# Attention scores: exponentials and row maxima taken one PSUM bank at a time, key and query matmuls interleaved

## What was changed

Exponentials and maxima are issued per bank (two heads) in place of per pair of banks, so there are 128 of each, on 512 columns. Each semaphore is counted per bank: a key matmul waits for the exponential of its own bank in the step before, a query matmul for the maxima of its own bank. Where a step holds both kinds, a bank's key matmuls (one row group) alternate with the query matmuls of the other row group; the first step of every second sequence, and the last sequence, keep them apart.

```diff
--- before.py
+++ after.py
@@ -405,7 +405,7 @@
                 for w in range(2 if i else 1):
                     after(sp, a_lo, 2 * i + w + 1)
                     sp.dma_start(stack_dram[w].rearrange("s p n -> p s n"), HL[:, w, :, :]).then_inc(a_sw[w], 16)
-                after(sp, a_sk, 8 * i - 8)
+                after(sp, a_sk, 16 * i - 16)
                 for w in range(2 if i else 1):
                     sp.wait_ge(a_sw[w], 16 * (i + 1))
                     stack_rows(sp, w, i % 2)
@@ -909,10 +909,12 @@
                 act.activation(nmT[:, :], bank[7][:, 0:256], ACT.Copy).then_inc(a_nte, 1)
 
             def exponentials(n, p):
-                after(act, a_sk, 4 * n + p + 1)
                 after(act, a_pv, 2 * n - 1 if p < 2 else 2 * n)
-                act.activation(PT[:, p % 2, 4 * (p // 2):4 * (p // 2) + 4, :].rearrange("p s n -> p (s n)"),
-                               PS[:, 0:2, :].rearrange("p a n -> p (a n)"), ACT.Exp, scale=DH ** -0.5).then_inc(a_ex, 1)
+                for par in range(2):
+                    s = 4 * (p // 2) + 2 * par
+                    after(act, a_sk, 8 * n + 2 * p + par + 1)
+                    act.activation(PT[:, p % 2, s:s + 2, :].rearrange("p s n -> p (s n)"), bank[par], ACT.Exp,
+                                   scale=DH ** -0.5).then_inc(a_ex, 1)
 
             def sums(n):
                 after(act, a_pv, 2 * n + 2)
@@ -1391,11 +1393,13 @@
 
             def maxima(n, p, first=2):
 
-                after(dve, a_sc, 4 * n + p + 1)
                 after(dve, a_ntr, n)
-                rows_ = nm[:, p // 2, :].rearrange("p (a h) -> p a h", a=2)[:, :, 2 * (p % 2):2 * (p % 2) + 2]
-                dve.tensor_reduce(rows_, PS[:, first:first + 2, :].rearrange("p a (c n) -> p a c n", c=2),
-                                  AX, ALU.max, negate=True).then_inc(a_mx, 1)
+                for o in range(2):
+                    par = 1 - o
+                    after(dve, a_sc, 8 * n + 2 * p + o + 1)
+                    heads = nm[:, p // 2, QB * par + 2 * (p % 2):QB * par + 2 * (p % 2) + 2]
+                    dve.tensor_reduce(heads, PS[:, first + par, :].rearrange("p (c n) -> p c n", c=2),
+                                      AX, ALU.max, negate=True).then_inc(a_mx, 1)
 
             def divide(n):
                 after(dve, a_turn, n + 1)
@@ -1768,40 +1772,67 @@
             def stack(buf, which, g, par, b, at, w):
                 return QK[buf][QB * par:QB * par + 3 * DH, 4 * which + g, b * T + at:b * T + at + w]
 
+            def queries(n, buf, b, p, par, c, first):
+
+                g = 2 * (p % 2) + c
+                return mm(PS[:, first + par, c * T:(c + 1) * T], stack(buf, 0, g, par, b, (p // 2) * P, P),
+                          stack(buf, 1, g, par, b, 0, T), True, True)
+
+            def keys(n, buf, b, p, par, c):
+
+                g, s = 2 * (p // 2) + c, 4 * (p // 2) + 2 * par + c
+                return mm(PS[:, par, c * T:(c + 1) * T], stack(buf, 1, g, par, b, (p % 2) * P, P),
+                          stack(buf, 0, g, par, b, 0, T), True, False)
+
+            def less_maximum(p, par, c):
+
+                s = 4 * (p // 2) + 2 * par + c
+                r = slice(QB * par, QB * par + 3 * DH)
+                return mm(PS[:, par, c * T:(c + 1) * T], sel[r, s, :], nmT[r, :], False, True)
+
             def scores_q(n, buf, b, p, first=2, behind=0):
 
-                after(pe, a_mx, 4 * n + p - behind)
+                for o in range(2):
+                    after(pe, a_mx, 8 * n + 2 * p + o - 1 - 2 * behind)
+                    for c in range(2):
+                        last = queries(n, buf, b, p, 1 - o, c, first)
+                    last.then_inc(a_sc, 1)
+
+            def scores_k(n, buf, b, p):
+
+                if p == 0:
+                    after(pe, a_nte, n + 1)
                 for par in range(2):
+                    after(pe, a_ex, 8 * n + 2 * p + par - 1)
                     for c in range(2):
-                        g = 2 * (p % 2) + c
-                        last = mm(PS[:, first + par, c * T:(c + 1) * T], stack(buf, 0, g, par, b, (p // 2) * P, P),
-                                  stack(buf, 1, g, par, b, 0, T), True, True)
-                last.then_inc(a_sc, 1)
+                        keys(n, buf, b, p, par, c)
+                        last = less_maximum(p, par, c)
+                    last.then_inc(a_sk, 1)
+
+            def scores(n, buf, b, p, buf_q):
+
+                if p == 0:
+                    after(pe, a_nte, n + 1)
+                for par in range(2):
+                    after(pe, a_ex, 8 * n + 2 * p + par - 1)
+                    after(pe, a_mx, 8 * n + 8 + 2 * p + par - 1)
+                    keys(n, buf, b, p, par, 0)
+                    queries(n + 1, buf_q, 1 - b, p, 1 - par, 0, 2)
+                    less_maximum(p, par, 0)
+                    queries(n + 1, buf_q, 1 - b, p, 1 - par, 1, 2).then_inc(a_sc, 1)
+                    keys(n, buf, b, p, par, 1)
+                    less_maximum(p, par, 1).then_inc(a_sk, 1)
 
             def maxima(n):
-                after(pe, a_mx, 4 * n + 4)
+                after(pe, a_mx, 8 * n + 8)
                 after(pe, s_h3, n - 1)
                 for q in range(2):
                     last = pe.transpose(bank[7][:, q * P:(q + 1) * P], nm[:, q, :], IDN)
                 last.then_inc(a_ntr, 1)
 
-            def scores_k(n, buf, b, p):
-
-                if p == 0:
-                    after(pe, a_nte, n + 1)
-                after(pe, a_ex, 4 * n + p)
-                for par in range(2):
-                    for c in range(2):
-                        g, s = 2 * (p // 2) + c, 4 * (p // 2) + 2 * par + c
-                        o = PS[:, par, c * T:(c + 1) * T]
-                        r = slice(QB * par, QB * par + 3 * DH)
-                        mm(o, stack(buf, 1, g, par, b, (p % 2) * P, P), stack(buf, 0, g, par, b, 0, T), True, False)
-                        last = mm(o, sel[r, s, :], nmT[r, :], False, True)
-                last.then_inc(a_sk, 1)
-
             def weigh(n, i, buf, b, hs):
 
-                after(pe, a_ex, 4 * n + 2 * hs + 2)
+                after(pe, a_ex, 8 * n + 4 * hs + 4)
                 if hs == 0:
                     after(pe, a_ou, n)
                     after(pe, a_vs, i + 1)
@@ -1840,11 +1871,13 @@
                 for b in range(2):
                     n = 2 * i + b
                     for p in range(4):
-                        scores_k(n, buf, b, p)
-                        if b and p == 0 and not end:
-                            after(pe, a_stk, i + 2)
-                        if not (b and end):
-                            scores_q(n + 1, buf if b == 0 else 1 - buf, 1 - b, p)
+                        if (b and end) or (b and p == 0):
+                            scores_k(n, buf, b, p)
+                            if not end:
+                                after(pe, a_stk, i + 2)
+                                scores_q(n + 1, 1 - buf, 0, p)
+                        else:
+                            scores(n, buf, b, p, buf if b == 0 else 1 - buf)
                         if p == 0 and (b or not first):
                             turn_sums(n - 1)
                         if b == 0 and p == 0 and i > 1:
```

## The computation

```python
def _L1_attn_ref(x, Wq, Wk, Wv, bq, bk, bv, Wo, bo):
    Q = jnp.einsum('bsd,hde->bhse', x, Wq) + bq[None, :, None, :]
    K = jnp.einsum('bsd,hde->bhse', x, Wk) + bk[None, :, None, :]
    V = jnp.einsum('bsd,hde->bhse', x, Wv) + bv[None, :, None, :]
    scores = jnp.einsum('bhqe,bhke->bhqk', Q, K) * scale
    attn = jax.nn.softmax(scores, axis=-1)
    out = jnp.einsum('bhqk,bhke->bhqe', attn, V)
    ...
    return jnp.einsum('bsd,de->bse', concat, Wo) + bo
```

## The kernel as it stood

| what | value |
|---|---|
| time, median of 3 runs | 932.06 us (929.58 to 933.65) |
| the profiled execution: its time, its span | 928.91 us, 927.1 us |
| TensorE matmul busy, whole span | 654.8 us (71%) |
| VectorE / ScalarE / GpSimd busy, whole span | 589.0 / 393.0 / 497.6 us |
| first and last start of an attention exponential | 513.7 us, 735.7 us (64 of them) |
| from 600 to 630 us: TensorE / VectorE / ScalarE busy | 24.29 / 20.82 / 16.61 us |
| the same stretch: granted TensorE clock | 0.83 of full speed |

### One profiled run, no edit

How to read it: one execution, slowest core, us unless ns; L and a number is a source line. 1 busy time by engine, 2 the same in 40 slices (tenths; PEclk the granted TensorE clock), 3 DMA queues, 4 the chain that set the end, 5 groups by cost and what they waited for, 6 DMA issues and landing times.

```text
span 927.1 us, 19920 instructions
## 1 busy us (share of the span) xinstructions
PE 654.8 (71%) x5788; PEld 487.8 (53%) x5789; DVE 589.0 (64%) x1584; ACT 393.0 (42%) x764; POOL 497.6 (54%) x712
## 2 busy tenths in 40 slices
PE   3979777676405999999934787878878824998700
PEld 2768454344204888888922444454545414887600
DVE  3478699779743767776753667766566443776516
ACT  1345434224402555555523555565555421555500
POOL 6789580266781777764441214453534452777740
PEclk9989997776557999999976788788797756999955
DMA  6599999211314231211133211212120002333235
GB/s 210 152 342 295 310 306 327 82 35 47 136 43 138 65 99 53 60 53 53 36 129 110 80 58 44 72 47 69 58 69 24 25 29 70 91 101 97 63 99 183
DMA packets 63289, 101.07 MB, mean 109 GB/s; under 512 B 10330, under 2 KB 43870, under 8 KB 62464
## 3 DMA queue, kind: packets, MB, share of 16 engines
q1 hardware_dynamic: 50784, 73.40, 25.6%
q0 software_dynamic: 11696, 26.32, 8.9%
q10 hardware_dynamic: 752, 0.66, 0.2%
HBM read 77.19 MB, written 59.31 MB: 147 GB/s over the span
## 4 chain that ended last, share of the span: by engine, by line
PE 46%; DVE 17%; POOL 14%; issue 12%; ACT 5%; DMA 4%; SPq 1%; DVEq 1%; ACTq 0%; POOLq 0%
PE PS L1483 34%; PE PS L1712 8%; POOL xbuf L619 5%; POOL region L468 3%; DVE early L1397 3%; POOL ybuf L656 2%; DVE h L1308 2%; PE PS L1681 2%; ACT xn L941 2%; DVE work L1158 2%; PE PS L1523 2%; DMA ybuf<-work 1%; ACT work L914 1%; DVE work L1148 1%; DVE work L1151 1%
## 5 line engine op out<-in xcount | busy, mean ns | idle before, releaser
L656 POOL DMA_INDIRECT ybuf<-work x160 | 171.6, 1073 | 113.0 <-ACT work L882 69.6
L619 POOL DMA_INDIRECT xbuf<-xrow,pos x128 | 137.1, 1071 | 145.6 <-DVE pos L1219 94.0
L1483 PE MATMUL PS<-work,region 128*128 128x256 bf16 (+1 forms) x1472 | 163.8, 345 | 0.0
L869 ACT ACTIVATE work<-PS 128x512 f32<-128x512 f32 x120 | 71.6, 597 | 157.9 <-PE PS L1483 157.9
L1283 DVE TENSOR_TENSOR work<-work,PS 128x512 f32<-128x512 f32 x120 | 82.5, 687 | 69.6 <-PE PS L1483 60.1
L1483 PEld LDWEIGHTS PS<-work,region 128*128 (+1 forms) x1472 | 108.1, 109 | 30.6 <-issue 12.5
L1397 DVE TENSOR_REDUCE early<-PS 128x4 f32<-128x1024 f32 x64 | 78.1, 1222 | 68.6 <-PE PS L1483 60.8
L1712 PE MATMUL PS<-region,work 128*128 x1440 | 100.1, 219 | 5.3 <-ACT work L882 4.4
L1712 PEld LDWEIGHTS PS<-region,work 128*128 128x128 bf16 x1440 | 88.2, 98 | 12.0 <-issue 8.5
L1288 DVE TENSOR_TENSOR work<-work 128x512 bf16<-128x512 f32 x120 | 87.5, 729 | 1.3 <-ACT work L873 1.2
L1483 PE MATMUL PS<-early 128*128 128x256 f32 x280 | 76.3, 406 | 7.9 <-DVE early L1069 4.7
(11 more groups left out here) (324 smaller groups left out, 1200.2 us busy)
## 6 DMA issues: line engine op xcount, KB each, us to landing
xbuf<-blank SPq DMA_DIRECT2D x2, 16640.0 KB, 92.8
early<-xbuf SPq DMA_DIRECT2D x80, 130.0 KB
region<-ybuf SPq DMA_DIRECT2D x32, 256.0 KB, 4.8
region<-stack_dram SPq DMA_DIRECT2D x90, 64.0 KB
region<-w SPq DMA_DIRECT2D x2, 2048.0 KB, 12.4
stack_dram<-HL SPq DMA_DIRECT2D x15, 256.0 KB, 2.1
region<-w POOLq DMA_DIRECT2D x3, 1024.0 KB, 5.6
ybuf<-work POOLq DMA_INDIRECT x160
```

The lines of the kernel that those rows point to most:

```text
L619: pool.indirect_dma_start(flat, bass.IndirectOffsetOnAxis(ap=pos[:, t, k:k + 1], axis=0), xra[:, t, 2 * k:2 * k + SENT], None).then_inc(s_ ...
L656: pool.indirect_dma_start(ybuf, bass.IndirectOffsetOnAxis(ap=dest[:, n, a:a + 1], axis=0), ysb[:, n % 4, a, :], None, bounds_check=2 * CAP ...
L869: act.activation(sg[:, j % 2, :], bank[2 * (j % 2)], ACT.Silu).then_inc(f_sg, 1)
L1483: return pe.matmul(o, lhsT, rhs, start=first, stop=last)
```

## Forecast, written ahead of the run

The prediction took TensorE to set the pace in attention, busy about 0.8 of the time. From 932 us it took 12 us of waits and added 5 us of fixed cost: 925 us, range 914 to 935.

## On the chip

The kernel now needs 1.2% less time.

| | before | after |
|---|---|---|
| median of 9 runs each | 933.14 us | 920.73 us (916.17 to 927.28) |
| ratio, 95% interval | | 0.9876 (0.9852 to 0.9901) |
| the profiled execution: time, span | 928.91, 927.1 us | 923.52, 921.7 us |
| TensorE / VectorE / ScalarE busy, whole span | 654.8 / 589.0 / 393.0 us | 653.3 / 593.2 / 397.0 us |

What follows compares the result with a forecast made beforehand.

Steps and rivals of the forecast that it cites:

- The first bank releases the next key matmuls 0.42 us earlier: Attention steps: a pair of exponentials takes ScalarE 1.018 us, 512 columns 0.597 us, so next key matmuls may start 0.42 us earlier.
- About 12 us of these waits go: TensorE's idle time in attention for exponentials, maxima and weight loads: about 12 us expected to go through quicker bank release.
- the upper bound: Most a quicker release can give in attention: 19.7 us, with 8.4 us as the lower end.
- The added fixed cost, 0.18 and 0.15 us a step: Split exponentials and maxima over 64 steps: 11 us more of ScalarE, 10 us of VectorE; 5 us expected to count.
- a quarter by the prediction's estimate (5 us): Share of the 21 us added ScalarE and VectorE work that counts, where TensorE waits for work behind them.
- Nothing from the order of the matmuls: TensorE's score matmuls: same in number and size, so no gain or loss expected from their new order.
- The way to be slower, waits moving to the second bank and to the joint wait: Attention: nothing is hidden, half of the fixed costs, 10 us, stands on the chain: 942 us; chance of slower 0.15.

## Looking back

### Why the prediction was right in time, and where its sum was not

The change made the kernel 12.4 us faster (933.1 to 920.7 us); 925 us with a range of 914 to 935 had been forecast, as 12 us of shorter waits less 5 us of added fixed cost.

Sequences come in pairs, "even" and "odd", and each goes through four steps; a step runs from its first selector matmul to that of the next. Step lengths are those at full clock (2.4 GHz).

**Main cause.** TensorE's next matmuls start earlier because a bank is released by its own half of the work, and this pays only because the interleaved order keeps the other row group at work meanwhile. With the old order put back, all else as in the change, the kernel took 936.2 us, slower than before; with one exponential per pair of banks 926.6 us; with one maxima reduction per pair 931.6 us; with the new order alone 936.3 us (ratio to before 1.0035). So each part, taken out, costs half of the gain or all of it, and the order alone gives none; the split of exponentials alone or of maxima alone in the old order was not run. Where the time went: the even first step became 0.31 us shorter (its maxima come earlier), the even second and the odd second 0.3 us each (the first exponential releases the next matmuls), the even third 0.13 us longer; if all eight pairs were alike, 6 to 9 us in all, an estimate. Executions with equal mean clock (0.828 to 0.832) still differ by some 9 us (928.6 and 919.5 us, the means of eight and five), so the greater part of the gain does not need the clock.

**The first bank releases the next key matmuls 0.42 us earlier: right, a little less in the trace.** The even second step, whose end hangs on an exponential, went from 3.30 to 3.00 us. When all instructions were left as in the change but TensorE waited for both exponentials, the step took 3.36 us and the kernel 925.5 us (ratio to before 0.995, with the change 0.988).

**"About 12 us of these waits go": wrong in size.** TensorE's waits for exponentials fell from 5.9 to 2.0 us, those for maxima ahead of score matmuls rose from 2.3 to 4.0 us, and all its waits together fell by 3.9 us. The idle time of the weight loads (16.4 us), from which the upper bound was taken, fell only to 13.7 us: it also counts time in which matmuls still ran.

**The added fixed cost, 0.18 and 0.15 us a step: wrong in size.** It was taken as two times the length of one instruction. Two exponentials back to back took 1.09 us in the middle case (1.05 to 1.14) where one large one took 1.02, because the second starts before the first has ended; two maxima 1.29 us (1.26 to 1.37) where one took 1.23. ScalarE's busy time for exponentials grew by 4.2 us, not by 11, and VectorE's for all maxima by 5.0 us (78.1 to 83.1), not by 10. What of this stands on the chain, a quarter by the prediction's estimate (5 us), no run measured by itself.

**"Nothing from the order of the matmuls": the step that failed.** The matmuls are the same in number and size, but each uses 48 of TensorE's 128 rows, in one of two row groups, and in the traces two row groups work at a time only while both have matmuls that wait for nothing. With per-bank waits and the old order the first bank's four matmuls ran one by one, 0.11 us apart; TensorE's busy time from 530 to 740 us was 178.3 us, against 172.0 us in the kernel before at the same mean clock (0.82), and the kernel took 936.2 us. With query matmuls of the same row group interleaved in place of the other's, the starts of a step's twelve matmuls spread over 0.79 in place of 0.56 us at full clock, and the kernel took 952.1 us; a part of that, not taken apart, is a lower clock (0.71 from 530 to 740 us, with the change 0.85). The order has a second effect: the first query bank is done early, the maxima start 0.39 in place of 0.76 us after the step's first selector matmul, and the even first step, which waits for a count that VectorE makes behind the maxima, fell from 4.23 to 3.92 us. That tiles of TensorE can load weights and multiply in parallel is what the Trainium skill says in TensorEngine Tiling (Array Packing) (Tiling Modes, Key Properties). The trace agrees: matmuls of the two row groups start within 0.02 us of each other.

**What the sum did not have: the clock.** The prediction took no account of it. The time that TensorE's clock stood at 1.2 GHz fell from 327 to 311 us (means over all runs). By steps that occur at both levels these 16 us are worth 5 to 7 us, by the scatter of the kernel before's own 31 executions 4 us: a third to about half of the gain, and which is not settled. Nor is the cause of the falls. In the kernel before the clock fell twice after TensorE's wait for the count in an even first step (1.37 us in one case). In the three kernels where this step took 3.9 us (the change, exponentials in pairs, the wait for both exponentials) it never did so; in the kernel before, the old order, maxima in pairs and the order alone, with 4.2 us and more, two or three times. This link is one of counts: with the change one such wait of 1.70 us brought no fall, and the two falls make 6.8 of the 15 us that the attention stage stood less at 1.2 GHz in the profiled executions. What decides a fall stays open.

**The way to be slower, waits moving to the second bank and to the joint wait:** both are there, at a small price. The second bank's wait costs 0.13 us in the even third step (2.27 to 2.40 us). The joint wait became large only with maxima in pairs: 12.3 us of waiting for maxima in place of 4.0. Even there the odd first step, longer by 0.50 us than with the change, cost nothing by itself: the step behind it, which ends with norms on other engines, was shorter by as much.

So the time was right partly by luck, by errors that cancel: the waits that went were overrated by some 8 us (12 expected, 3.9 by the list of waits), the fixed cost was overrated too, and what order and clock give was left out.

### What to carry to other kernels

When small matmuls of two row groups share TensorE, a finer wait on one of them can take the partner away, as it did here, so put matmuls of the other row group, which wait for something else, next to it in program order. Splitting an evacuation in two costs little when the halves run back to back (about 0.07 us a step here), and pays where a bank's release or the first half's result is what the next step hangs on. Read a step that became longer together with the one behind it: if that one ends with work of other engines, it takes the difference up. And compare executions of equal clock before a gain is put down to the clock, or to anything else.

### What the runs showed of the hardware

- In the kernel before, program order is key, selector, key, selector of one row group, and then of the other. In the trace the records start as two key matmuls at once (599.76 us), then two selector matmuls (599.88 us), so matmuls of the second row group start ahead of earlier ones of the first. The Trainium skill says in TensorE: Matmul & The Clock Gate (The mechanism) that matmuls start and end in program order without reordering; here the trace differs, and the measurement decides.
- The clock was at 1.2 GHz for most of the time from 530 to 740 us (0.71 mean) in the kernel where TensorE waited least and was busy longest, with key and query matmuls of the same row group alternating (952.1 us); there it fell in five even sequences' first steps as well. Busy time itself grows at the lower clock, so this does not show which came first.
